# A graph network on one core: table numbers loaded without range checks and behind the first weighting; four ordering batches per three payload pairs

### Which function is being tuned?

```python
# layer 0 (edge sums of an MLP)
h = relu(concat([x[dst], edge_attr]) @ W1a + b1a) @ W1b + b1b
agg = segment_sum(h, src, n) / max(count, 1)
# layer 1, three times (relations and attention with 4 heads)
h_rel = segment_sum(ht[src, etype], dst, n) + h @ W_loop[l] + b_rel[l]
e = leaky_relu(el[src] + er[dst], 0.2)
ex = exp(e - segment_max(e, dst, n)[dst])
alpha = ex / segment_sum(ex, dst, n)[dst]
h_gat = segment_sum(alpha[:, :, None] * z[src], dst, n)
h = relu(concat([h_rel, h_gat]) @ W_fuse + b_fuse)   # layer 0 of 3 also gated
# layer 2
agg = segment_sum(x[src], dst, n)                    # then MLP with batch norm
# layer 3 (Chebyshev, three times)
agg = segment_sum((X * dinv)[src], dst, n) * dinv
```

### What does the change do?

`windows` leaves the range checks of the 16 numbers out. In `slot` the weighting of the batch's first group of rows (`values` with group 0) now comes ahead of the load of the numbers. On ACT, one loop now goes through 13 times four batches with three payload pairs, and the ten remaining pairs follow behind all batches.

```diff
--- before.py
+++ after.py
@@ -1123,7 +1123,8 @@
 
                 _, at = nc.values_load_multi_w_load_instructions(
                     wreg[which][0:1, bass.ds(b * BODY, BODY)], engines=[mybir.EngineType.DVE],
-                    min_val=0, max_val=NW - 1)
+                    min_val=0, max_val=NW - 1, skip_runtime_bounds_check_because=
+                    "each is the count of NW comparisons less one, the first of which always holds")
                 return at
 
             def accumulate(r, i, j, at):
@@ -1314,8 +1315,8 @@
                     c.begin(rnd)
                     if m > 0:
                         pb, pm_, ps = b - 1, m - 1, (m - 1) % RING
+                        values(pb, pm_, ps, 0)
                         at = windows(1, pb)
-                        values(pb, pm_, ps, 0)
                         rescale(pb, at)
                     else:
                         c.link(dve, v.memset(fexp[:, :], 1.0))
@@ -1558,13 +1559,13 @@
                               ).then_inc(is_stT[u], 16)
 
             pay0f = pay0[:, :, :, FE:FE + 2]
-            with act.Fori(0, PAIRS // 2) as i:
-                for u in range(2):
-                    pay(1, 0, field0, pay0f, i * 2 + u)
-                    one_hots_turned(i * 2 + u, u)
-            pay(1, 0, field0, pay0f, PAIRS - 1)
-            for b in range(PAIRS - 1, NB):
-                one_hots_turned(b, b % 2)
+            with act.Fori(0, NB // 4) as i:
+                for u in range(4):
+                    if u < 3:
+                        pay(1, 0, field0, pay0f, i * 3 + u)
+                    one_hots_turned(i * 4 + u, u % 2)
+            with act.Fori(NB // 4 * 3, PAIRS) as k:
+                pay(1, 0, field0, pay0f, k)
 
             with act.Fori(0, ITERS) as i:
                 for g in range(GROUPS):
```

### What does the profiler show before the change?

The page is one execution under the profiler, slowest core; times in us unless marked ns, Lnnn a source line. Parts: engine busy times, 40 slices in busy tenths (PEclk is TensorE's granted clock), DMA queues, the critical chain, the costliest instruction groups (busy, mean ns, idle before and its releaser), DMA issues.

```text
span 14792.3 us, 175648 instructions
## 1 busy us (share of the span) xinstructions
PE 7211.3 (49%) x31719; PEld 5535.1 (37%) x31719; DVE 6728.6 (45%) x21354; ACT 1440.4 (10%) x4017; POOL 7944.1 (54%) x8233
## 2 busy tenths in 40 slices
PE   0001555666566666666667566644443443443443
PEld 0001555555334444344443444423333333333332
DVE  7721555444355554455553555533334334334334
ACT  0010111222210002200003000030001000000000
POOL 0777776665035552155530555507754774774774
PEclk9999666777687667877778777765555555555555
DMA  2000333223374443844436544422222223223224
GB/s 100 1 24 25 126 126 112 71 71 68 140 273 132 129 131 80 340 132 131 131 106 267 177 131 131 131 75 53 53 55 91 53 53 89 52 53 89 52 53 106
DMA packets 652848, 1557.48 MB, mean 105 GB/s; under 512 B 298394, under 2 KB 334942, under 8 KB 602824
## 3 DMA queue, kind: packets, MB, share of 16 engines
q0 software_dynamic: 303392, 635.15, 17.2%
q1 hardware_dynamic: 334184, 837.75, 15.6%
q10 hardware_dynamic: 14976, 81.80, 1.4%
HBM read 1000.52 MB, written 556.74 MB: 105 GB/s over the span
## 4 chain that ended last, share of the span: by engine, by line
PE 22%; issue 19%; DVE 17%; POOL 14%; DMA 13%; DVEq 11%; ACT 3%; SPq 0%; POOLq 0%; ACTq 0%
DVEq L1124 10%; POOL rec_d L816 8%; PE psum L1867 7%; POOL arena L822 6%; DMA tab_d<-arena 4%; PE psum L1889 4%; DMA arena<-chtab_d,srcr 4%; PE psum L1773 4%; DVE arena L1134 3%; PE psum L1693 3%; DVE arena L1253 3%; DMA arena<-h_d,srcr 1%; PE psum L1687 1%; DVE arena L1244 1%; DMA rec_d<-arena 1%
## 5 line engine op out<-in xcount | busy, mean ns | idle before, releaser
L822 POOL DMA_INDIRECT arena<-tab_d,idxr x2496 | 2439.3, 977 | 3534.9 <-SPq L670 1666.9
L1773 PE MATMUL psum<-arena 128*128 128x129 f32 x8320 | 2053.9, 423 | 2510.9 <-DMA arena<-chtab_d,srcr 1656.1
L822 POOL DMA_INDIRECT arena<-chtab_d,srcr x2496 | 2357.0, 944 | 1275.0 <-issue 1188.4
L1773 PEld LDWEIGHTS psum<-arena 128*128 128x128 f32 x8320 | 1761.5, 312 | 2788.3 <-issue 2099.8
L1867 PE MATMUL psum<-arena 128*128 128x260 f32 x4992 | 1933.8, 553 | 1294.3 <-DVE arena L1244 1240.0
L816 POOL DMA_INDIRECT rec_d<-arena x1568 | 1570.1, 1001 | 879.0 <-issue 502.1
L1867 PEld LDWEIGHTS psum<-arena 128*128 128x128 f32 x4992 | 1326.2, 280 | 1639.3 <-issue 1271.1
L1134 DVE TENSOR_TENSOR arena<-arena,psum 128x129 f32 x4160 | 1202.9, 289 | 1458.8 <-PE psum L1773 1011.1
L1393 DVE TENSOR_SCALAR arena<-iota,low 128x128 f32<-128x128 f32 x3328 | 771.4, 307 | 1225.3 <-issue 1225.2
L1253 DVE TENSOR_TENSOR arena<-arena,psum 128x260 f32 x2496 | 1059.2, 424 | 481.7 <-PE psum L1867 271.6
L822 POOL DMA_INDIRECT arena<-h_d,srcr x832 | 785.3, 944 | 573.9 <-issue 546.2
(11 more groups left out here) (281 smaller groups left out, 8007.2 us busy)
## 6 DMA issues: line engine op xcount, KB each, us to landing
tab_d<-arena SPq DMA_DIRECT2D x156, 2080.0 KB, 8.1
arena<-oh_d SPq DMA_DIRECT2D x156, 1024.0 KB, 5.5
arena<-ohT_d SPq DMA_DIRECT2D x156, 512.0 KB, 6.7
oh_d<-arena ACTq DMA_DIRECT2D x52, 1024.0 KB
arena<-tab_d,idxr POOLq DMA_INDIRECT x2496
arena<-chtab_d,srcr POOLq DMA_INDIRECT x2496
arena<-rec_d SPq DMA_DIRECT2D x212, 132.0 KB, 2.2
ohT_d<-arena ACTq DMA_DIRECT2D x52, 512.0 KB, 5.0
```

Of the source, the lines that this page charges most:

```text
L822: nc.gpsimd.indirect_dma_start(out=dst, out_offset=None, in_=table, in_offset=bass.IndirectOffsetOnAxis(ap=at, axis=0)).then_inc(done, 16)
L1773: mm(bank[2 + t][:, 0:width], onehot[:, g, t, :], src[:, t, 0:width], start=True, stop=True).then_inc(summed, 1)
```

### What were the times without the change?

| what | value |
|---|---|
| median of 3 runs | 14793.68 us (14791.87 to 14797.13) |
| the profiled execution | 14794.21 us, span 14792.3 us |
| PE busy | 7211.3 us (49%) |
| PE weight loads busy | 5535.1 us (37%) |
| DVE busy | 6728.6 us (45%) |
| ACT busy | 1440.4 us (10%) |
| POOL busy | 7944.1 us (54%) |
| chain of waits: line 1124 on DVE's sequencer (DVEq) | 10% of the span |
| chain of waits: "issue" | 19% of the span |

### What happened to the run time?

The edit saved 7.2% of the run time.

The kernel after takes 13736.4 us at the median (13726.08 to 13744.41) against 14794.14 us: a ratio of 0.9285, 95% interval 0.9268 to 0.9301, so 1,058 us less. The forecast was 13,814 us.

A forecast was written before the change was run, and what follows sets the result against it. It took the load's checks on DVE to lie on layer 1's path, with POOL's gathers as cap. Savings of 890, 75, 10 and 25 us, less 20, made 980 us, so 13,814 us, range 13,640 to 13,990.

The forecast's parts named there:

- Layer 1: DVE's 5.66 us stand before the weighting leaves each batch whole: 156 x 5.7 = 890 us less.
- The reason given: In layer 1, without checks and behind the weighting, the load runs beneath PE's 3.83 us of sums.
- The cap by the gathers: POOL's 832 gathers of 1.25 us need at least 1,040 us a pass; layer 1's pass, at 1,174, stays above.
- Layer 0's pass: It takes 1,131 us, so the gathers' cap leaves at most 90 us to save; 75 counted.
- Plain passes: The four plain passes already run at the gathers' pace; 10 us counted.
- The ordering stage: Batches running ahead of the pairs take the last batches and the steps behind them from the end: 25 us.
- The 20 us taken off: Taken off the 1,000 us sum for the stretch where gathers and sums get in each other's way.
- The slow end: Register operations stay, batches keep 20.7 us, ten late pairs add 200 us: 14,990 us; chance of slower 0.03.

### Why was the prediction right, and where it was off?

**The main cause is the range checks on DVE's sequencer.** Each of the 416 loads of 16 table numbers was followed by 16 register operations of 183 ns and 16 asserts, some 4.4 us that count as no engine's busy time. With the checks taken out alone the kernel took 14040.5 us, 751 us less; layer 1 gave 651 us (4.2 us for each of its 156 batches) and layer 0's stage 115 us. The new place of the load is worth 294 us more of layer 1 (1.9 us a batch) once the checks are out, and nothing with them in. The ACT loop is worth some 15 us in the trace, too little for its own measurement to tell from nothing (14783.8 us alone against 14791.8).

**Layer 1: mechanism right, size a little low.** The forecast was that the 5.66 us in which DVE stood before the weighting leave each batch whole, 890 us. Layer 1 gave up 945 us, 6.06 us a batch. In a pass of 52 batches DVE's waits for the load fell by 4.8 us a batch, not 5.7, since the load still costs 0.55 us behind the weighting and a wait of some 6 us at the end of each loop of six batches stays. The term left out is DVE's waiting for PE's block sums: PE now starts them ahead of the load, and those waits fell from 90.8 to 31.9 us a pass, 1.1 us a batch. PE itself works no faster over the pass. In windows inside the first pass the mean matmul of the block sums took 555 ns before (1,400 us) and 551 after (1,080 us), at a granted clock of 0.70 and 0.69:

```profile
L1868 PE MATMUL psum<-arena 128*128 128x260 f32 x1551 | 596.3, 551 | 137.9 <-DVE arena L1245 121.6 <-DVE arena L1254 16.3
```

**The reason given was half of it.** The forecast said that the load runs beneath PE's first sums (3.83 us). That holds for a load of 1.1 us. A load with its checks, 5.7 us, does not fit beneath them: with the load moved and the checks kept, DVE reached the next steps late, PE paused in the middle of the batch instead of at its start, the granted clock in layer 1 fell from 0.70 to 0.62, PE was busy 1,008 instead of 852 us in 1,400 us, and the time was 14786.7 us, unchanged. That the place of the pause lowered the clock is the reading of the trace: no run changed the pauses and nothing else. What the clock did there fits the page "TensorE: Matmul & The Clock Gate" of the Trainium skill (Part 1: The HAM clock gate), which gives PE two levels, 1.2 and 2.4 GHz; the trace of that run agrees, the same 32 small matmuls taking 6.83 us in one batch, at a granted clock of 0.50, and 3.83 us in the next, at 0.95.

**The cap by the gathers was rightly left aside in layer 1, but only just.** The forecast put it at 832 x 1.25 us = 1,040 us a pass and the pass at 1,174; it came out at 1,167. With a quarter of the gathers left out, layer 1 lost 33 of 4,475 us, 0.2 us a batch, so the gathers set next to nothing there yet.

**Layer 0's pass: mis-sized by its window.** The forecast was 75 us, at most 90, from a pass of 1,131 us. That window ended at 3,622 us, while the last add of the pass ran at 3,663 us: it held 800 of the pass's 832 gathers, 16 having run before it and 16 coming after. From the clearing of the table to the last add the pass took 1,172 us and now takes 1,060, so 112 us less, and POOL's waits for DVE fell from 131 to 9 us. From its first to the end of its last gather POOL now takes 1,046 us: the cap of 1,040 holds, and the pass has come down to it.

**Plain passes and ordering.** The plain passes were forecast to give 10 us because they run at the gathers' pace; that stage, with all from the last add of layer 1 on, took 5,097 us before and 5,104 after. The reason was right and even the 10 us were too much. The ordering stage was forecast at 25 us and gave 17: the scatters themselves end 13 us later, but DVE is no longer the last. The 20 us taken off for gathers and sums in each other's way did not appear. By the traces the terms were 890, 75, 10, 25 and -20 and came out as 945, 112, -7 and 17, with no fifth. So three terms were 112 us too low together and two 25 us too high; that these offset each other in part is luck.

**The slow end did not come.** It rested on the register operations staying, and on batches that keep a pace of 20.7 us with ten pairs behind them. With ACT's new loop as the only change, the batches were done more than 200 us before the last scatter: the old pace was that of the pairs that ACT took in turn with the batches, not of the batches.

### What carries over to other kernels?

An engine's sequencer can be the bound while every engine looks half idle: "issue" before an instruction that has all it needs, and register instructions on the chain, are where to look, and one row of counts and durations prices them. Before a serial piece is moved beneath another engine's work, compare its length with that work: here 5.7 us of load and checks beneath 3.83 us of sums only moved the wait, and what PE saved in waiting it lost in work at a lower granted clock. Check that a window used for a cap holds the whole pass, by its count of instructions.

### What did the runs show of the hardware?

- With the load moved and the checks kept, PE's waits for the weighting fell from 399.5 to 124.4 us in 1,400 us, while a new one of 135.5 us appeared in the middle of the batches; the granted clock fell from 0.70 to 0.62, and the mean matmul of the block sums took 614 instead of 555 ns. The length of one pause does not settle it: in the kernel after, behind a pause of 8.2 us at a loop's jump as behind one of 1.6 us in the next batch, the second group of sums took the same 2.02 us. With the checks out and the load in its old place, the mean matmul took 580 ns at a granted clock of 0.67.
- At the end of each loop of six batches, DVE waits 6 to 7 us (6.36 us at one jump before, 6.93 us at one after) for nothing that the profile shows, on the path. The change left that alone: a batch behind a jump takes 27.6 to 27.9 us in the first pass of the kernel after, where the batches shown are 20.65 us apart. The page "Runtime: NRT & Kernel Launch" of the Trainium skill (Instruction fetch mechanics) says that a taken branch to a place outside the prefetched pages waits for a fetch; these waits fit that, but no run here varied the jump.
- Without the range checks the stage with the four plain passes took 5,102 to 5,105 us in three traces, with them 5,097 us in three. Why it is 5 to 8 us longer stays open; nothing was tried on it.
